# A six-stage Perceiver kernel: first stage reordered, two key ranges joined before the projection, low parts of three key groups moved to GpSimd

### Which function is being tuned?

```python
q_hk = (hidden_q @ Wq.T).reshape(Bv, Sv, H, K)           # 64 rows, 16 heads of 128
q_big = jnp.einsum('bshk,hkq->bshq', q_hk, w_kc_q)
q_big = _apply_rope(q_big, sin_q[None, :, None, :], cos_q[None, :, None, :])
kv_r = _apply_rope(kv_c, sin_k[None], cos_k[None])       # 6272 rows of 64
q_r = jnp.einsum('bshq,hqr->bhsr', q_big, W_qr)
k_r = jnp.einsum('bld,hdr->bhlr', kv_r, W_kr)
scores = jnp.einsum('bhsr,bhlr->bhsl', q_r, k_r)
attn = jax.nn.softmax(scores, axis=-1)
ctx_c = jnp.einsum('bhsl,bld->bhsd', attn, kv_r)
ctx_lat = jnp.einsum('bhsd,hkd->bhsk', ctx_c, w_kc_kv)
return ctx_lat.transpose(0, 2, 1, 3).reshape(Bv, Sv, H * K) @ Wo.T
```

### What was edited?

- First stage: TensorE adds the mask and turns x first, and makes the keys of stage a behind them. Three small loads move back in the queue, behind the first parts of the context.
- The load of x_wo is cut in two; its second half goes behind x_wq and x_kcq.
- For key groups 9, 10 and 11 ScalarE writes a second, full-precision copy to SBUF, and GpSimd subtracts the high part from it in VectorE's place.
- VectorE's sums of unit 1 are kept in PSUM instead of SBUF. In unit 2 GpSimd takes tiles 40 and 43 as well.
- The maxima of unit 2 are spread over 15 steps of unit 1, not 16.
- The context sums and denominators of units 0 and 1 are joined by a row of weights, which TensorE broadcasts over the partitions, and then projected once.

```diff
+POOL_KEYS = (9, 10, 11)
+MAX_STEPS = (7, 15)
-    return (t in (12, 13, 15), t in (5, 12, 19, 26), t % 3 != 1 or t > 38)[u]
+    return (t in (12, 13, 15), t in (5, 12, 19, 26), t % 3 != 1 or t > 43)[u]
...
-            load("b", dt_row[:, :], dram["dt"].partition_broadcast(P))
-            load("b", columns, dram["columns"])
-            load("b", temp, dram["temp"].partition_broadcast(P))
...
                     load("awo", a_wo[:, :, :], dram["a_wo"])
+                    load("b", dt_row[:, :], dram["dt"].partition_broadcast(P))
+                    load("b", columns, dram["columns"])
+                    load("b", temp, dram["temp"].partition_broadcast(P))
...
-            load("wo", x_wo[:, :, :], dram["x_wo"])
+            load("wo", x_wo[:, 0:GH, :], dram["x_wo"][:, 0:GH, :])
             load("wq", x_wq[:, :, :], dram["x_wq"])
             load("kcq", x_kcq[:, :, :], dram["x_kcq"])
+            load("wo_late", x_wo[:, GH:X_H, :], dram["x_wo"][:, GH:X_H, :])
...
+            for i, n in enumerate(POOL_KEYS):
+                at_k = slice(n * BANK, (n + 1) * BANK)
+                pool.wait_ge(ev("keys_f32"), i + 1)
+                pool.wait_ge(ev("keys_high"), n + 1)
+                pool.tensor_tensor(keys[L:2 * L, at_k], key_f32[:, i, :], keys1[0:L, at_k].bitcast(F32),
+                                   ALU.subtract).then_inc(ev("keys_low_pool"), 1)
...
+                if n in POOL_KEYS:
+                    act.activation(key_f32[:, n - POOL_KEYS[0], :], bank(n % 2, rows=slice(0, L)),
+                                   ACT.Copy).then_inc(ev("keys_f32"), 1)
...
+            def join_units():
+
+                row = bank(ROW_BANK, GQ)
+                dve.wait_ge(ev("den_joined"), 2)
+                dve.wait_ge(ev("w_row"), 1)
+                link(dve, dve.tensor_tensor(den_dve[0][:, :], row, den_dve[0][:, :], ALU.mult))
+                dve.tensor_tensor(den_dve[1][:, :], den_dve[1][:, :], den_dve[0][:, :], ALU.add).then_inc(
+                    ev("den_joined"), 1)
+                dve.wait_ge(ev("ctx_un"), 1)
+                link(dve, dve.tensor_tensor(ctx_un[:, 0, :], row, ctx_un[:, 0, :], ALU.mult))
+                dve.wait_ge(ev("weighted"), UNIT_BASE[2])
+                dve.tensor_tensor(ctx_un[:, 1, :], bank(ACC_BANK[1], GQ), ctx_un[:, 0, :], ALU.add).then_inc(
+                    ev("ctx_joined"), 1)
...
-                if m < GH and m % 2:
-                    keys_low(9 + m // 2)
+                if m == GH - 1:
+                    keys_low(KGROUPS - 1)
...
             keep_warm(W["start"], 7)
+            loaded(pe, "cst")
+            mask_scores("a")
+            turn_x("a", nrm, "a")
             loaded(pe, "awkv")
             for c in range(DC):
                 ins = pe.matmul(bank(1, S, c * S), a_wkv[:, c * P:(c + 1) * P], a_ctx[:, 0, :],
                                 start=True, stop=True)
             ins.then_inc(ev("a_k_psum"), 1)
-            loaded(pe, "cst")
-            turn_x("a", nrm, "a")
-            mask_scores("a")
...
-                    if u == 2 and k in DEN_STEPS:
-                        v = DEN_STEPS.index(k)
-                        pe.wait_ge(ev("den_joined"), v + 1)
-                        sum_columns(v).then_inc(ev("den_cols"), 1)
-                    if u == 2 and k in OUT_STEPS:
-                        output(OUT_STEPS.index(k))
+                    if u == 2 and k == ROW_STEP:
+                        pe.wait_ge(ev("w_old"), 1)
+                        for j in range(QT):
+                            ins = pe.matmul(bank(ROW_BANK, P, j * P), w_old[:, j:j + 1].broadcast_to([P, P]), ident,
+                                            start=True, stop=True)
+                        ins.then_inc(ev("w_row"), 1)
+                    if u == 2 and k == DEN_STEP:
+                        pe.wait_ge(ev("den_joined"), 3)
+                        sum_columns(1).then_inc(ev("den_cols"), 1)
+                    if u == 2 and k == OUT_STEP:
+                        output(1)
```

More of the change, by code:

```diff
@@ L125 @@
 SHIFT_BANK = 5
+POOL_KEYS = (9, 10, 11)
+ROW_BANK = 7
 DEN_BANK = (6, 6, 1)
-DEN_ACC_BANK = 5
+DEN_ACC_BANK = (None, 0, 5)
 MAX_ROW_BANK = (4, 7, 7)
 MAX_EARLY = 2
+MAX_STEPS = (7, 15)
 OUT_BANK = (((7, 0), (7, 1), (4, 0), (4, 1)),) * 2 + (((6, 0), (7, 0), (2, 0), (3, 0)),)
@@ L132 @@
 QUERIES_STEP = 2
-JOIN_STEP, JOIN_TILE = 2, 44
-DEN_STEPS, OUT_STEPS = (5, 7), (11, 13)
+JOIN_STEP, JOIN_TILE = 2, 45
+ROW_STEP, DEN_STEP, OUT_STEP = 1, 7, 11
 def key_slices(u):
@@ L146, in maxes_at @@
     early = 0 if u else MAX_EARLY
-    steps, total = (UNIT_TILES[u] + 1) // 2 - 1, MAX_BASE[u + 2] - MAX_BASE[u + 1] - early
+    steps, total = MAX_STEPS[u], MAX_BASE[u + 2] - MAX_BASE[u + 1] - early
     return range(early + total * k // steps, early + total * (k + 1) // steps) if k < steps else range(0)
 def summed_on_dve(u, t):
-    return (t in (12, 13, 15), t in (5, 12, 19, 26), t % 3 != 1 or t > 38)[u]
+    return (t in (12, 13, 15), t in (5, 12, 19, 26), t % 3 != 1 or t > 43)[u]
 def sums_done(u, t):
@@ L174 @@
 NORMS = ("a", "b", "c", "d", "e", "f")
+ATTENTIONS = ("a", "e")
 def variances(t):
@@ L187 @@
 LOADS = dict(x=1, cst=1, cst_late=1, awkv=2, awq=1, awo=1, b=3, bw=2, cgu_first=1, lora=3, cgu=1, cdown=1, ctx0=1, ctx1=1,
-             rope0=1, rope1=1, wr=2, wo=2, wo_twice=2, wq=1, kcq=1, small=3, ew=2, fgu=2, fgu_late=1, fdown=6)
+             rope0=1, rope1=1, wr=2, wo=2, wo_late=1, wo_twice=2, wq=1, kcq=1, small=3, ew=2, fgu=2, fgu_late=1, fdown=6)
 GU_EARLY = 5
@@ L265, in build @@
         ctx_un = at("ctx_un", R9, [P, UNITS, GQ])
+        key_f32 = at("key_f32", R9, [L, len(POOL_KEYS), BANK])
         d_acc = at("d_acc", R9 + 1536, [P, D])
@@ L271, in build @@
         w_old = at("w_old", R9 + 2440, [P, QT])
-        d_den = at("d_den", R9 + 2448, [P, QT])
         d_inv = at("d_inv", R9 + 2456, [P, UNITS, QT])
@@ L493, in _ @@
             pool.tensor_copy(q_lm[0:L, 0:GQ], q_lm0[0:L, :].bitcast(F32)).then_inc(ev("q_low_twice"), 1)
+            for i, n in enumerate(POOL_KEYS):
[4 more added lines that the diff above has]
+                                   ALU.subtract).then_inc(ev("keys_low_pool"), 1)
+            pool.wait_ge(ev("keys_low_pool"), len(POOL_KEYS))
             hs = slice(GH, 2 * GH)
@@ L673, in _ @@
                         queries_high(1)
[L674 to L677, removed]
+                    if u == 1 and t == 3:
+                        act.wait_ge(ev("weighted"), UNIT_BASE[1])
+                        act.activation(ctx_un[:, 0, :], bank(ACC_BANK[0], GQ), ACT.Copy).then_inc(ev("ctx_un"), 1)
+                    if u == 1 and t == 3:
                         act.wait_ge(ev("w_diff"), 1)
@@ L686, in _ @@
             for j in (0, 2):
-                act.wait_ge(ev("d_out"), (UNITS - 1) * QT + j + 1)
+                act.wait_ge(ev("d_out"), QT + j + 1)
                 b, at_b = OUT_BANK[UNITS - 1][j]
@@ L789, in turned_twice @@
             def turned_twice(t, b=0):
-                dve.wait_ge(ev(t + "_xT_psum"), 1)
+                dve.wait_ge(ev("xT_psum"), 1 + NORMS.index(t))
                 src = bank(b, 2 * S).rearrange("p (c s) -> p c s", c=DC).unsqueeze(2)
@@ L819, in value_blocks @@
                 dve.tensor_tensor(vbd[:, :].rearrange(split, e=2, d=hd), v.rearrange(split, e=2, d=hd), par,
-                                  ALU.mult).then_inc(ev(t + "_vbd"), 1)
+                                  ALU.mult).then_inc(ev("att_vbd"), 1)
             def softmax(t):
@@ L843, in softmax @@
                 link(dve, dve.reciprocal(row_inv[:, 0:nh], row_sum[:, 0:nh]))
-                dve.wait_ge(ev(t + "_o_psum"), 1)
+                dve.wait_ge(ev("att_o_psum"), ATTENTIONS.index(t) + 1)
                 dve.tensor_tensor(oT[:, :].rearrange("p (h d) -> p h d", h=nh),
@@ L847, in softmax @@
                                   row_inv[:, 0:nh].unsqueeze(2).broadcast_to([P, nh, hd]),
-                                  ALU.mult).then_inc(ev(t + "_o"), 1)
-                dve.wait_ge(ev(t + "_oT_psum"), 1)
-                dve.tensor_copy(oT[:, :], bank(1, P)).then_inc(ev(t + "_oT"), 1)
+                                  ALU.mult).then_inc(ev("att_o"), 1)
+                dve.wait_ge(ev("att_oT_psum"), ATTENTIONS.index(t) + 1)
+                dve.tensor_copy(oT[:, :], bank(1, P)).then_inc(ev("att_oT"), 1)
             def add_columns(b):
@@ L890, in _ @@
             norm_b()
-            dve.wait_ge(ev("b_xT_psum"), 1)
+            dve.wait_ge(ev("xT_psum"), 1 + NORMS.index("b"))
             for c in range(DC):
@@ L1035, in sum_probs @@
                 done, n = sums_done(u, t)
-                acc = bank(DEN_ACC_BANK, GQ) if u == 2 else den_dve[u][:, :]
+                acc = bank(DEN_ACC_BANK[u], GQ) if u else den_dve[0][:, :]
                 dve.wait_ge(ev("probs"), UNIT_BASE[u] + t + 1)
                 if not any(summed_on_dve(u, w) for w in range(t)):
+                    if u == 1:
+                        dve.wait_ge(ev("ctx_un"), 1)
```

(79 more changed lines are left out.)

### What does the profiler show before the change?

How to read it: one execution, slowest core, us unless ns; L and a number is a source line. 1 busy time by engine, 2 the same in 40 slices (tenths; PEclk the granted TensorE clock), 3 DMA queues, 4 the chain that set the end, 5 groups by cost and what they waited for, 6 DMA issues and landing times.

```text
span 263.3 us, 3827 instructions
## 1 busy us (share of the span) xinstructions
PE 244.6 (93%) x1421; PEld 141.1 (54%) x1421; DVE 176.6 (67%) x373; ACT 103.1 (39%) x194; POOL 83.7 (32%) x76
## 2 busy tenths in 40 slices
PE   6999999979978999998999897999999998889994
PEld 2446944668866475554566453355454545454452
DVE  1268876738799868898687784635675475685532
ACT  2024264565861344343335340735336542031310
POOL 1041000000002986548597877334315200000000
PEclk9999999999999999999999999999999999999999
DMA  6999999930050000079993000000000007100000
GB/s 176 357 422 416 407 423 435 429 108 0 2 136 23 2 1 0 0 275 423 273 221 76 2 0 0 0 1 2 0 1 0 2 0 264 64 2 0 2 0 11
DMA packets 8290, 32.65 MB, mean 124 GB/s; under 512 B 1232, under 2 KB 2960, under 8 KB 6864
## 3 DMA queue, kind: packets, MB, share of 16 engines
q1 hardware_dynamic: 8048, 32.24, 34.3%
q10 hardware_dynamic: 224, 0.16, 0.2%
HBM read 31.29 MB, written 0.07 MB: 119 GB/s over the span
## 4 chain that ended last, share of the span: by engine, by line
PE 57%; DVE 18%; DMA 12%; SPq 9%; issue 2%; ACT 1%; POOL 0%; DVEq 0%
PE ps L1548 17%; DMA x_kcq<-x_kcq 12%; DVE key_max L1030 10%; SPq L381 9%; PE ps L1534 7%; PE ps L1516 7%; PE ps L1540 6%; PE ps L1690 4%; PE ps L1708 2%; PE ps L1570 2%; PE ps L1484 2%; PE ps L1389 1%; DVE den_dve L1047 1%; PE ps L1457 1%; DVE ps L1047 1%
## 5 line engine op out<-in xcount | busy, mean ns | idle before, releaser
L667 ACT ACTIVATE probs<-ps 128x512 f32<-128x512 f32 x98 | 53.4, 600 | 76.2 <-PE ps L1540 74.7
L489 POOL TENSOR_TENSOR den_pool<-den_pool,probs 128x512 f32<-128x512 f32 x52 | 67.4, 1297 | 42.0 <-ACT probs L667 37.5
L1030 DVE TENSOR_REDUCE key_max<-ps 128x1 f32<-128x484 f32 (+3 forms) x104 | 61.9, 652 | 14.1 <-PE ps L1516 13.6
L1548 PE MATMUL ps<-probs,kv 128*64 128x512 f32 x196 | 48.1, 604 | 0.0
L1516 PE MATMUL ps<-keys,q_hh 128*128 128x484 f32 (+3 forms) x104 | 39.7, 423 | 3.7 <-DVE key_max L1030 3.3
L1534 PE MATMUL ps<-q_hh,keys 128*128 128x512 f32 x98 | 40.1, 414 | 0.2 <-ACT probs L667 0.2
L1540 PE MATMUL ps<-q_lm,keys 66*128 66x512 f32 x98 | 38.5, 396 | 0.0
L1047 DVE TENSOR_TENSOR ps<-ps,probs 128x512 f32<-128x512 f32 x34 | 23.8, 700 | 19.8 <-ACT probs L667 17.8
L1516 PEld LDWEIGHTS ps<-keys,q_hh 128*128 128x128 f32 x104 | 18.9, 189 | 20.1 <-DVE key_max L1030 17.3
L1534 PEld LDWEIGHTS ps<-q_hh,keys 128*128 128x128 f32 x98 | 18.4, 189 | 16.6 <-issue 10.5
L457 POOL TENSOR_TENSOR vec<-vec 64x1 f32<-64x1 f32 (+1 forms) x6 | 3.4, 569 | 68.8 <-DVE vec L718 47.9
(11 more groups left out here) (254 smaller groups left out, 299.4 us busy)
## 6 DMA issues: line engine op xcount, KB each, us to landing
l_gu<-c_gu SPq DMA_DIRECT2D x2, 2048.0 KB, 19.7
l_gu<-f_gu SPq DMA_DIRECT2D x1, 3072.0 KB, 12.5
l_gu<-f_gu SPq DMA_DIRECT2D x1, 2112.0 KB, 7.6
l_down<-c_down SPq DMA_DIRECT2D x1, 2048.0 KB, 26.4
x_wo<-x_wo SPq DMA_DIRECT2D x1, 2048.0 KB, 26.8
x_wq<-x_wq SPq DMA_DIRECT2D x1, 2048.0 KB, 29.2
x_kcq<-x_kcq SPq DMA_DIRECT2D x1, 1536.0 KB, 31.4
l_down<-f_down SPq DMA_DIRECT2D x2, 768.0 KB, 17.7
```

Of the source, the lines that this page charges most:

```text
L489: pool.tensor_tensor(acc, acc, probs[:, (UNIT_BASE[u] + t) % PROBS, :], ALU.add).then_inc(ev(done), 1)
L667: act.activation(probs[:, n % PROBS, :], bank(SCORE_BANK[n % 3], GQ), ACT.Exp).then_inc(ev("probs"), 1)
L1030: dve.tensor_reduce(key_max[:, UNIT_GROUP[u], j, k:k + 1], bank(MAX_BANK[n % 3], b - a), AX, ALU.max).then_inc(ev("key_max"), 1)
L1548: pe.matmul(bank(ACC_BANK[u], GQ, rows=slice((t % 2) * L, (t % 2) * L + L)), kv[:, UNIT_FIRST[u] + t, 0:L], probs[:, (UNIT_BASE[u] + t) % ...
```

### How long did it take before?

| | |
|---|---|
| median of 3 runs | 265.24 us |
| profiled execution | 265.12 us |
| its span | 263.3 us |
| TensorE busy | 244.6 us (93%) |
| VectorE busy | 176.6 us (67%) |
| ScalarE busy | 103.1 us (39%) |
| GpSimd busy | 83.7 us (32%) |
| chain that ended last | TensorE 57%, VectorE 18%, the load of x_kcq 12%, the issuing of loads 9% |

### Did it help?

Faster: a run takes 3.4% less time than it did.

The kernel takes 256.14 us (median of 4 runs, 254.76 to 258.39), before it 265.44 us (4 runs): ratio 0.966, 95% interval 0.959 to 0.974. The four runs differ with TensorE's mean granted clock: 258.39 us at 0.972, 256.22 and 256.07 at 0.987, 254.76 at 0.997.

What follows compares the result with a forecast made beforehand. Up to 57.75 us the chain of small stages and then x_kcq's load were taken to bind; in unit 2 TensorE is never idle for long. 2.4 + 1.7 + 2.0 = 6.1 us gave 259.1 us, between 256.6 and 261.8.

Steps and rivals of the forecast that it cites:

- The step that failed: Unit 1: one join moved out and maxima ending a step earlier, hiding most of the 1 us boundary wait; 1.7 us.
- the sums' move to PSUM: Unit 1: VectorE's sums, 1.42 us each in SBUF, lie on the chain; in PSUM 0.70 us; within the 1.7 us.
- The front: Up to 57.75 us: x_kcq landing about 2.4 us earlier, 1.3 us usable; stage a's order 1.4 us; together 2.4 us.
- The maxima of unit 0: 69 to 84 us: VectorE loses three subtractions, ScalarE gains three 0.56 us copies before the queries' copy; nothing counted.
- Unit 2: One projection (1.88 us) and column sum (0.79) go, weight-row products (0.7) come: 2.0 us; buffers absorb 4.5 us of joins.
- The way to a slower kernel: ScalarE's copies delay queries 1.7 us, joins run buffers dry about 4.5 us, against gains 2.4 and 2.0: 267.0 us; slower 0.03.

### Why was the prediction right in its direction and 3 us short?

**The main cause.** The kernel went from 265.4 to 256.1 us chiefly because TensorE no longer waits for VectorE's maxima in unit 1, the second of the three units of the long cross attention: from its row of maxima to the next unit's it went from 48.7 to 44.1 us, 4.6 of the 9.0 us between the two profiled spans. Three changes aimed at it: the maxima over 15 steps instead of 16, VectorE's sums in PSUM instead of SBUF, and the join of the denominators' parts moved to the next unit. The first is enough almost alone: with 15 steps and the other two taken back the unit took 44.4 us. With 16 steps and the other two kept it took 46.0 us, and with all three taken back 48.7 us. So what each wins cannot be added up: 4.3 us for the steps alone, 2.7 us for the other two alone, 4.6 us for all three.

**The step that failed: 1.7 us for unit 1.** The prediction took "part of" TensorE's 3.3 us of waits for maxima and most of one wait of about 1 us at the unit's end, 1.7 us in all. In that unit the trace of before had 2.7 us of waits for maxima and 1.0 us for the row of maxima at its end, and all 3.7 us went. The waits should have been asked for over that stretch and counted whole. The other 0.9 us is TensorE's own busy time for the same products (45.0 against 44.1 us), for which the prediction had no term. Most of it is not a price of the waits: with 16 steps and the other two changes kept, no product waits for a maximum, and yet the busy time is 44.85 us, 0.7 above that with 15 steps. What in the order of the products costs it was not traced.

**Why the steps count for so much.** The kernel's formula spreads 52 maxima. Over 16 steps it gives 3, 3, 3, 4 and so on, with a four at steps 3, 7, 11 and 15, counted from 0. VectorE's join stands at the end of step 2, its sums of tiles 19 and 26 at the end of steps 10 and 14: each just ahead of a four. With all three changes taken back, TensorE waited 0.90 to 0.91 us three times, about 2 us behind exactly these three operations of 1.48 to 1.50 us, and not at step 7, which has no long operation ahead of it. Over 15 steps the fours stand at the even steps from 2 on, so that three maxima follow the join and the sum of tile 19, and none the sum of tile 26. The maxima also end a step early, and the last of them and their row are made while TensorE has other products. That two things have to meet, an operation of 1.5 us and a four right behind it, fits all five runs. It is argued from them and not shown alone: over 15 steps the same operations took only 0.92 us (the join and the sum of tile 19), so that their place and their length changed together, and a sum of 1.18 us just ahead of a four cost no wait. My reasoning that the sums' move to PSUM wins time holds with 16 steps, where it and the later join took the three waits for maxima away, and is worthless with 15, where the sums back in SBUF alone left the unit at 44.1 us. With 16 steps and the short sums the unit is 1.85 us longer, 1.1 of them idle, nearly all at its end. How much of the 4.3 us belongs to the counts and how much to the earlier end was not run separately.

**Why a sum took 1.5 us.** In the trace before, VectorE's adds of two SBUF tensors took 0.69 us at 112.9 us, where GpSimd stood idle, and 1.49 to 1.50 us at 121.6, 144.4 and 156.3 us, where GpSimd was adding. With one operand in PSUM they took 0.69 us beside GpSimd. The Trainium skill's "SBUF — State Buffer", section "SBUF: two separate sides", says that a VectorE operation with two SBUF inputs and a GpSimd operation that reads SBUF lock each other out for a whole instruction. The traces agree in the lengths: those beside GpSimd, 0.83 to 1.78 us, lie between the add's own 0.69 us and that plus one GpSimd add of 1.28 us.

**The front, 2.4 us forecast.** This term was the smaller of two: the weights of x_kcq landing 2.4 us earlier, and TensorE gaining 1.3 us of wait and 1.4 us from the first stage's order. Both parts were too small. The weights landed at 53.7 us instead of 57.7, 4.0 us earlier, and TensorE's wait of 1.3 us for them went. With the load of x_wo whole again they landed at 56.4 us, so by one execution of each some 2.7 of the 4.0 us belong to the split. And stage b started 3.8 us earlier, not 1.4. With the new order TensorE has no idle gap ahead of the mask, and its products run at the higher of its two clocks (2.4 GHz) from about 7 us on; before, they ran at the lower one (1.2 GHz) until about 16 us, behind a gap of 1.4 us. With three warming products fewer, and so a gap of 1.37 us in the same new order, stage b started 3.5 us later again, while its first real product started only 0.5 us later. With the old order back the gap was only 0.39 us, and the clock still rose at about 16 us; whether so short a gap does it, or the order itself, no run separates. The Trainium skill's "TensorE: Matmul & The Clock Gate", section "What's actually happening", says that the lower clock is the default and that activity releases it; the two traces agree. Of those 3.8 us the profiled execution kept 0.7 at the end of stage c, because the granted clock stood at half from about 31 to 37 us: 8 products of the mixture took 3.68 us, where two runs without the fall show 1.94. In those two, which differ from the changed kernel only in unit 1, the product with the last weights began at 54.4 and 53.6 us instead of 55.9, after waits of 1.8 and 1.2 us for weights of the mixture. So the front won 1.9 us with the fall and 3.4 and 4.2 us in the two runs without it, against 2.4 forecast: that the profiled 1.9 us lies near the forecast is chance. Two parts were too small, and the fall of the clock, which took most of the surplus back, had no term.

**The maxima of unit 0, nothing forecast.** The stretch became 0.8 us shorter (15.25 to 14.41 us). That ScalarE's three copies would eat what VectorE saves was nearly right: the copy of the queries ended at 76.1 us and TensorE waited 1.6 us for it, where it had waited 1.0 before. But VectorE had by then worked off part of its backlog: six maxima were left behind it instead of eight. No run took this change back alone. The longer wait may have a price that this trace does not show: in six of the eight other profiled executions the granted clock fell to half right behind it, and the stretch took 16.0 us instead of 14.4. In the one profiled execution of the kernel before, with a wait of 1.0 us, it did not fall there.

**Unit 2, 2.0 us forecast, 1.7 measured.** One projection (1.88 us) and one sum (0.79 us) went as said. The row of weights took 1.05 us, not the 0.7 estimated. VectorE's burst of joins ran from 160.4 to 164.5 us and no product waited for it: TensorE's only wait for probabilities in the unit is 0.2 us, as before.

**The way to a slower kernel** that the prediction named, ScalarE's copies delaying the queries by 1.7 us and the burst of joins emptying the buffers for 4.5 us, did not come: in the profiled execution neither made the stretch in which it stands longer, and the 1.6 us that a fall of the clock behind the copies takes in other executions is far below what unit 1 gave.

### What carries over to other kernels?

Where two engines hand work to each other through a few buffers, ask for the waits of that stretch, count them whole, and look at what stood on the slower engine just ahead of each: here three operations of 1.5 us met three bursts of four, and spreading the bursts over one step less was worth 4.3 us. When several changes aim at one wait, undo each alone and all together: two of the three here cost nothing to undo alone, since the third covers what they cover. At the start of a kernel, look for gaps in TensorE's work: a gap of 1.4 us cost 3.5 us behind it here.

### What did the runs show of the hardware?

- The granted clock reads 1.00 in every window of the first 16 us of the kernel before, while 512-column bf16 products started 0.43 us apart there (0.21 us later on). At the start the lengths tell the clock, not that row.
- The granted clock falls to half in places that move from run to run. In the first 50 us it stood at half between about 31 and 40 us in five profiled executions (the changed kernel, the sums in SBUF, the 15 steps alone, the four warming products, the first stage undone), from 19 to 42 us with x_wo whole, from 18 to 45 us with only the join back, and not at all in two (all three changes to unit 1 taken back, the 16 steps alone). Between 75 and 89 us, right behind TensorE's wait for the queries, it fell in six, among them those two. Idle time stood ahead of each: TensorE was busy 1.70 of the 2 us from 28 to 30 us in the changed kernel, 0.41 of 2 us from 72 to 74 us with the 16 steps, 0.89 of 2 us from 16 to 18 us with x_wo whole. But not each such gap brings a fall: the same wait of 1.6 us ahead of 76 us brought none in the changed kernel, nor 1.69 busy of the 2 us from 28 us on with the three changes to unit 1 taken back. What decides it stays open; the four runs of the changed kernel spread over 3.6 us.
